# Mixture of experts: nine pieces of the shared expert kept for the gap between routing and tiles, and routed rows padded to 128 and worked as 72 pairs of halves

### Which function is being tuned?

```python
TOPK, G, E, INTER = 2, 4, 16, 128
def _L1_ffn_ref(x, gate_w, gate_b, We1, be1, We2, be2, We3, be3, ws1, bs1, ws2, bs2, ws3, bs3):
    xf = x.reshape(-1, 256)
    weights, idx = _gate(xf, gate_w, gate_b)     # softmax of 16 scores, 2 of 4 groups kept, top 2 experts
    combine = (jax.nn.one_hot(idx, E, dtype=xf.dtype) * weights[..., None]).sum(1)
    h1 = jnp.einsum('td,edi->tei', xf, We1) + be1
    h3 = jnp.einsum('td,edi->tei', xf, We3) + be3
    h = jax.nn.silu(h1) * h3
    yo = jnp.einsum('tei,eid->ted', h, We2) + be2
    y = jnp.einsum('te,ted->td', combine, yo)
    z = jax.nn.silu(xf @ ws1 + bs1) * (xf @ ws3 + bs3) @ ws2 + bs2
    return (y + z).reshape(x.shape)
...
x = x + _layernorm(_L1_ffn_ref(_layernorm(x, axis=-1), ...), axis=-1)
```

### What does the change do?

A piece of the shared expert is now a unit, numbered 0 to 47. Tables (`PE_UNTIL`, `ACT_UNTIL`, `DVE_UNTIL`) say up to which unit each engine goes at each point of a group; PE has done 39 at the end of routing. Two more run ahead of the table's transposition and the last seven ahead of the tiles. The keeping of the shared result moves from DVE, with its bias, to an ACT copy; DVE adds the bias in place between tiles, in every second iteration from 4 to 66. A tile is 128 rows, of which there are 144 at most; two are worked at once as a pair, so that there are 72 iterations. Each half has its own load, expert number, weights, silu, product and bias. A third `wx` pair, the place of the small tables, the depth of `xr` (7 to 6) and the number of id columns (4 to 8) change with it.

```diff
-TT = 2 * P
+TT = P
...
-    NT2 = (2 * B * S + NE * (TT - 1)) // TT
+    TQ = 2
+    NT2 = -(-((2 * B * S + NE * (TT - 1)) // TT) // TQ) * TQ
+    NP, TW = NT2 // TQ, TQ * TT
     REG = B * S + TT
     DUMP = NE * REG
     LEAST = 2 * B * S // TT
     NDUMP = NT2 - LEAST
     SPARE = DUMP - LEAST * TT
-    TQ = TT // P
     XB = 4
-    GW = E + XB
+    XI = XB * TQ
+    GW = E + XI
     RW = GW + 1
-    XN, YB, XR, NPS = 4, 6, 7, 4
+    XN, YB, XR, NPS = 4, 6, 6, 4
     DEEP, IB = 3, 8
-    EVERY = NT2 // (XR + 1)
+    EVERY = NP // (XR + 1)
+    UNITS = 3 * G
+    PE_UNTIL = ((2, 2, 4), (4, 5, 6), (6, 7, 8), (8, 9, 11), (11, 12, 14), (14, 14, 16), (16, 17, 18), (18, 19, 21), (21, 22, 23), (23,
+                24, 26), (26, 27, 29), (29, 29, 31), (31, 31, 33), (33, 33, 35), (35, 36, 37), (37, 38, 39))
...
     def xt_of(g):
-        return xt[:, g % 2] if g else xt_first
+        if g == 0:
+            return xt_first
+        return xt[:, g % 2] if g < 3 else sh[:, g].rearrange("p t e -> p (t e)").rearrange("p (c n) -> p c n", c=EC)
+
+    def unit(n, hidden, down):
+
+        g, part = divmod(n - 2, 3)
+        if n < 2:
+            hidden(0, n)
+        elif n == UNITS - 1:
+            down(G - 1)
+        elif part == 1:
+            down(g)
+        else:
+            hidden(g + 1, part // 2)
 
     bank = [*banks[1], *banks[2], *banks[0], *banks[3]]
...
         def load_tile(i):
             if i >= XB:
                 sp.wait_ge(tx_ready, i - XB + 1)
                 sp.wait_ge(ids_ready, i - XB + 1)
                 sp.wait_ge(weights_kept, i - XB + 1)
-            first = sp.value_load(tab_i[0:1, 0, i:i + 1], min_val=0, max_val=DUMP + (NDUMP - 1) * TT)
-            sp.dma_start(xg[:, i % XB].rearrange("p t e -> p (t e)"), tile_rows(first)).then_inc(xg_loaded[i % XB], 16)
+            for t in range(TQ):
+                first = sp.value_load(tab_i[0:1, 0, i * TQ + t:i * TQ + t + 1], min_val=0, max_val=DUMP + (NDUMP - 1) * TT)
+                sp.dma_start(xg[:, i % XB, t], tile_rows(first)).then_inc(xg_loaded[i % XB], 16)
...
-            sp.wait_ge(sh_ready, 2 * G)
-            for i in range(NT2):
+            for i in range(NP):
...
     def tensor(pe):
+        tp_user, done = None, 0
+
+        def tp_free(c):
+
+            kind, g = tp_user
+            if kind == "inputs":
+                pe.wait_ge(xt_ready, g * EC + c + 1)
+            else:
+                pe.wait_ge(sh_ready, 2 * g + c + 1)
+
...
+        def shared_until(n):
+            nonlocal done
+            for i in range(done, n):
+                unit(i, hidden, down)
+            done = n
...
         def rest():
             for g in range(G):
-                hidden(g, 0)
+                one, two, three = PE_UNTIL[g]
+                shared_until(one)
                 if g + 1 < G:
                     transposes(g + 1)
-                hidden(g, 1)
+                shared_until(two)
                 if g + 1 < G:
                     logits(g + 1)
-                down(g)
+                shared_until(three)
                 counts(g)
+            shared_until(min(done + 2, UNITS))
             tiles_and_sums()
 
         def tiles_and_sums():
             pe.wait_ge(tab_ready, 2)
             for n in range(2):
-                ins = nc.tensor.matmul(tp[0][0:1, n * P:n * P + NT2], tab[0:NT2, n:n + 1], C["ident"][0:NT2, 0:NT2], start=True, stop=True)
+                for j, w in enumerate((P, NT2 - P)):
+                    ins = nc.tensor.matmul(rt[0:1, (2 * n + j) * P:(2 * n + j) * P + w], tab[0:w, n, j:j + 1], C["ident"][0:w, 0:w], start=True, stop=True)
             ins.then_inc(tabt_ready, 1)
+            shared_until(UNITS)
             pe.wait_ge(rows_ready, 5)
-            pe.wait_ge(sh_ready, 2 * G)
 
             def turn(i):
...
-            def expert(i):
-
-                return bass.ds(pe.value_load(tab_i[0:1, 1, i:i + 1], min_val=0, max_val=NE - 1), 1)
+            def experts_of(i):
+
+                return [bass.ds(pe.value_load(tab_i[0:1, 1, i * TQ + t:i * TQ + t + 1], min_val=0, max_val=NE - 1), 1) for t in range(TQ)]
 
             def inner(i):
                 pe.wait_ge(xgt_ready, i + 1)
-                pe.wait_ge(w13_ready, i + 1)
+                pe.wait_ge(w13_ready, TQ * (i + 1))
                 if i >= DEEP:
-                    pe.wait_ge(gx_done, i - DEEP + 1)
+                    pe.wait_ge(gx_done, TQ * (i - DEEP + 1))
                 for n in range(2):
-                    for c in range(EC):
-                        ins = nc.tensor.matmul(hx[i % DEEP][:, n * TT:(n + 1) * TT], wx[i % DEEP][:, n * W3 + c * P:n * W3 + (c + 1) * P], xgt[i % DEEP][:, c],
-                                               start=(c == 0), stop=(c == EC - 1))
+                    for t in range(TQ):
+                        for c in range(EC):
+                            ins = nc.tensor.matmul(hx[i % DEEP][:, n * TW + t * TT:n * TW + (t + 1) * TT], wx[i % DEEP][t][:, n * W3 + c * P:n * W3 + (c + 1) * P],
+                                                   xgt[i % DEEP][:, c, t * TT:(t + 1) * TT], start=(c == 0), stop=(c == EC - 1))
                 ins.then_inc(hx_ready, 1)
 
             def outer(i, one):
-                pe.wait_ge(gx_done, i + 1)
+                pe.wait_ge(gx_done, TQ * (i + 1))
                 if i >= DEEP:
-                    pe.wait_ge(unweighted, i - DEEP + 1)
+                    pe.wait_ge(unweighted, TQ * (i - DEEP + 1))
                 for t in range(TQ):
-                    ins = nc.tensor.matmul(yx[i % DEEP][:, t * E:(t + 1) * E], hg[i % DEEP][:, t * P:(t + 1) * P], xw[:, one, W2:W2 + E].rearrange("p x n -> p (x n)"),
+                    ins = nc.tensor.matmul(yx[i % DEEP][:, t * E:(t + 1) * E], hg[i % DEEP][:, t * P:(t + 1) * P], xw[:, one[t], W2:W2 + E].rearrange("p x n -> p (x n)"),
                                            start=True, stop=True)
                 ins.then_inc(yx_ready, 1)
...
+        def keep(g):
+            for n in range(2):
+                act.wait_ge(y_ready, 2 * g + n + 1)
+                act.activation(sh[:, g, 2 * n:2 * n + 2], y[n][:].rearrange("p (t e) -> p t e", t=2), ACT.Copy).then_inc(sh_ready, 1)
...
         def weights(i):
             if i >= DEEP:
                 act.wait_ge(hx_ready, i - DEEP + 1)
-            e = act.value_load(tab_i[0:1, 1, i:i + 1], min_val=0, max_val=NE - 1)
-            one = xw[:, bass.ds(e, 1), 0:W2].rearrange("p a n -> p (a n)")
-            act.activation(wx[i % DEEP], one, ACT.Copy).then_inc(w13_ready, 1)
+            for t in range(TQ):
+                e = act.value_load(tab_i[0:1, 1, i * TQ + t:i * TQ + t + 1], min_val=0, max_val=NE - 1)
+                one = xw[:, bass.ds(e, 1), 0:W2].rearrange("p a n -> p (a n)")
+                act.activation(wx[i % DEEP][t], one, ACT.Copy).then_inc(w13_ready, 1)
...
+            shared_until(UNITS)
             act.wait_ge(rows_ready, 5)
...
-                act.activation(sg[i % DEEP], hx[i % DEEP][:, 0:TT], ACT.Silu, bias=xw[:, bass.ds(e, 1), BI:BI + 1].rearrange("p x n -> p (x n)")).then_inc(sx_done, 1)
+                    act.wait_ge(gx_done, TQ * (i - DEEP + 1))
+                for t in range(TQ):
+                    e = act.value_load(tab_i[0:1, 1, i * TQ + t:i * TQ + t + 1], min_val=0, max_val=NE - 1)
+                    act.activation(sg[i % DEEP][:, t * TT:(t + 1) * TT], hx[i % DEEP][:, t * TT:(t + 1) * TT], ACT.Silu,
+                                   bias=xw[:, bass.ds(e, 1), BI:BI + 1].rearrange("p x n -> p (x n)")).then_inc(sx_done, 1)
...
-        def keep(g):
-            for n in range(2):
-                v.wait_ge(y_ready, 2 * g + n + 1)
-                v.tensor_tensor(sh[:, g, 2 * n:2 * n + 2], y[n][:].rearrange("p (t e) -> p t e", t=2),
-                                bcast(C["bs2"][:].unsqueeze(1), [P, 2, E]), ALU.add).then_inc(sh_ready, 1)
...
+            shared_until(min(max(done, DVE_UNTIL[G - 1][4] + 1), UNITS))
             v.wait_ge(tabt_ready, 1)
-            v.tensor_tensor(tab_i[:, 0], tp[0][0:1, 0:NT2], dump_row[:], ALU.add).then_inc(rows_ready, 1)
-            v.tensor_copy(tab_i[:, 1], tp[0][0:1, P:P + NT2]).then_inc(rows_ready, 1)
-
-            def expert(i):
-                return bass.ds(v.value_load(tab_i[0:1, 1, i:i + 1], min_val=0, max_val=NE - 1), 1)
+            v.tensor_tensor(tab_i[:, 0], rt[0:1, 0:NT2], dump_row[:], ALU.add).then_inc(rows_ready, 1)
+            v.tensor_copy(tab_i[:, 1], rt[0:1, 2 * P:2 * P + NT2]).then_inc(rows_ready, 1)
...
             def gated(i, one):
                 v.wait_ge(hx_ready, i + 1)
-                v.wait_ge(sx_done, i + 1)
                 if i >= DEEP:
                     v.wait_ge(yx_ready, i - DEEP + 1)
-                v.scalar_tensor_tensor(out=hg[i % DEEP], in0=hx[i % DEEP][:, TT:2 * TT], scalar=part_of(one, BI + 1, BI + 2), in1=sg[i % DEEP],
-                                       op0=ALU.add, op1=ALU.mult).then_inc(gx_done, 1)
```

(105 more changed lines are left out.)

88 lines of the change are left out of this document (53 added, 35 removed).

### Where does the old version spend its time?

How to read it: one execution, slowest core, us unless ns; L and a number is a source line. 1 busy time by engine, 2 the same in 40 slices (tenths; PEclk the granted TensorE clock), 3 DMA queues, 4 the chain that set the end, 5 groups by cost and what they waited for, 6 DMA issues and landing times.

```text
span 3286.9 us, 113937 instructions
## 1 busy us (share of the span) xinstructions
PE 3147.9 (96%) x45502; PEld 2192.8 (67%) x45502; DVE 2664.1 (81%) x6020; ACT 2331.7 (71%) x5053; POOL 1772.5 (54%) x3181
## 2 busy tenths in 40 slices
PE   8999899999999999999999998999989989969988
PEld 6777466666666666666666665888878876648873
DVE  7887899999999999999999992666665668856657
ACT  5665488888888888888888886776766666635533
POOL 1350377777777777777777776111111116646762
PEclk9999799999999999999999999999999999989999
DMA  7788433333333333333333323222126225346658
GB/s 236 233 279 276 86 86 89 88 85 81 86 87 92 85 81 84 88 91 86 81 84 87 89 57 104 71 82 79 65 70 183 65 80 156 118 139 194 195 176 332
DMA packets 355896, 396.57 MB, mean 121 GB/s; under 512 B 118632, under 2 KB 267112, under 8 KB 351272
## 3 DMA queue, kind: packets, MB, share of 16 engines
q1 hardware_dynamic: 340488, 349.31, 37.0%
q0 software_dynamic: 13728, 37.83, 3.2%
q10 hardware_dynamic: 1152, 2.14, 0.2%
HBM read 230.29 MB, written 157.25 MB: 118 GB/s over the span
## 4 chain that ended last, share of the span: by engine, by line
PE 86%; DVE 6%; ACT 2%; issue 2%; POOL 1%; DMA 1%; SPq 1%; POOLq 0%; ACTq 0%; DVEq 0%
PE att_st L724 16%; PE att_pv L798 15%; PE att_ring L758 8%; PE att_ring L724 7%; PE prj_qk L572 4%; PE ffn_hp L1163 3%; PE ffn_ya L1144 3%; PE ffn_ya L1595 3%; PE ffn_hp L2255 3%; PE ffn_yo L1174 3%; PE att_ring L779 2%; PE ffn_ya L2201 2%; PE ffn_yo L1626 2%; PE ffn_tp L2179 2%; PE prj_v L553 2%
## 5 line engine op out<-in xcount | busy, mean ns | idle before, releaser
L851 ACT ACTIVATE att_p<-att_st 128x512 f32<-128x512 f32 (+3 forms) x3072 | 1306.9, 492 | 275.0 <-PE att_st L724 254.0
L939 DVE TENSOR_REDUCE att_mcol<-att_ring 128x1 f32<-128x512 f32 (+1 forms) x2048 | 1232.5, 650 | 44.7 <-PE att_ring L763 23.3
L724 PE MATMUL att_st<-att_ops_more 99*32 99x512 bf16 (+3 forms) x9216 | 694.5, 325 | 2.2 <-ACT att_p L851 1.3
L798 PE MATMUL att_pv<-att_p,att_va_more 128*32 128x512 f32 (+3 forms) x4608 | 476.1, 485 | 3.3 <-POOL att_p L925 2.6
L724 PEld LDWEIGHTS att_st<-att_ops_more 99*32 99x32 bf16 x9216 | 275.0, 96 | 196.2 <-issue 68.6
L925 POOL TENSOR_SCALAR_AFFINE_SELECT att_p<-att_p 128x512 f32<-128x512 f32 x512 | 320.4, 636 | 155.4 <-ACT att_p L851 146.0
L758 PE MATMUL att_ring<-att_ops_more 96*32 96x256 bf16 (+5 forms) x6912 | 389.1, 286 | 0.1
L724 PE MATMUL att_ring<-att_ops_more 96*32 96x512 bf16 x3072 | 322.2, 383 | 1.1 <-DMA att_va_more<-values 1.0
L763 PE MATMUL att_ring<-c_mask,c_identb 128*32 128x32 bf16 (+2 forms) x5632 | 305.5, 187 | 0.0
L758 PEld LDWEIGHTS att_ring<-att_ops_more 96*32 96x32 bf16 x6912 | 182.4, 96 | 118.5 <-issue 36.5
L724 PE MATMUL att_st<-att_ops 99*32 99x512 bf16 (+3 forms) x3072 | 235.6, 328 | 8.4 <-DMA att_ops<-att_mpart 8.4
(11 more groups left out here) (352 smaller groups left out, 7156.7 us busy)
## 6 DMA issues: line engine op xcount, KB each, us to landing
att_ops_more<-parts SPq DMA_DIRECT2D x1152, 64.0 KB, 2.9
parts<-prj_pt SPq DMA_DIRECT2D x128, 384.0 KB, 3.5
att_ops<-parts SPq DMA_DIRECT2D x384, 64.0 KB, 2.8
moe_work<-moe_rows SPq DMA_DIRECT2D x79, 261.0 KB
values<-prj_vs SPq DMA_DIRECT2D x16, 1024.0 KB, 6.5
heads<-att_ofin SPq DMA_DIRECT2D x128, 128.0 KB, 3.0
ffn_os<-heads SPq DMA_DIRECT2D x16, 1024.0 KB, 4.9
c_xw<-moe_outs SPq DMA_DIRECT2D x16, 1024.0 KB, 8.8
```

The lines of the kernel that those rows point to most:

```text
L724: ins = nc.tensor.matmul(out[row:row + VC], stationary[:, row:row + VC], moving, start=start, stop=stop, tile_position=(0, row))
L798: ins = nc.tensor.matmul(op[row:row + VC, off:GN], va[t % SL][:, a, j, :], pr[:, g % R, b, off:GN], start=(j == 0), stop=(j == HB * (half ...
L851: act.activation(pr[:, g % R, b, off:GN], stp[(t * NST + n) % NS][:, off:GN], ACT.Exp, scale=SCALE).then_inc(exp_done, 1)
L939: ins = v.tensor_reduce(to[:, h, c, i % HB if c else i:(i % HB if c else i) + 1], of[:, 0:w], AX.X, ALU.max)
```

### How fast was the old version?

| | |
|---|---|
| time, median of 3 runs | 3292.74 us (3288.71 to 3294.76) |
| profiled execution: time, span | 3288.68 us, 3286.9 us |
| granted TensorE clock over the span | 0.98 |
| PE busy | 3147.9 us (96%) |
| DVE busy | 2664.1 us (81%) |
| ACT busy | 2331.7 us (71%) |
| POOL busy | 1772.5 us (54%) |
| share of PE in the chain that ended last | 86% |

### What happened to the run time?

Slower: a run takes 0.68% more time than it did.

| | before | after |
|---|---|---|
| time, median of four runs | 3290.72 us | 3316.99 us |
| ratio to before, 95% interval | | 1.0068 [1.0056, 1.0081] |
| span of the profiled execution (the marks below are from it) | 3286.9 us | 3310.6 us |
| last slots of routing written (DVE) | 2918.6 us | 2901.7 us |
| first product of the tiles (PE) | 2947.6 us | 2942.8 us |

The change makes the kernel slower by 0.7% (the two medians are 0.8% apart). The marks of the table split the 23.7 us between the two spans: 4.8 us are won ahead of the tiles, 27.9 us are lost in them (241.8 us from the first product to the last result before, 269.7 after), and the last stage is 0.6 us longer. The stages ahead, which the change leaves alone, took 3.7 us longer in the run after: the convolution's last write came at 2698.3 us before and at 2702.0 us after.

A forecast was written before the change was run, and what follows sets the result against it. The prediction took PE (TensorE) to bound routing and tiles, idle in the gap between. From 3293 us it took 26 off routing, added 4 in the gap and took 8 off the tiles: about 3263 us, range 3238 to 3284 us.

The forecast's parts named there:

- the pair in the tiles stage: Tiles: 72 pairs at 3.2 us take 231 us, 8 us less than 79 tiles at 3.02 us.
- TensorE's own cost: Tiles: halves of 128 columns cost PE no more than before; 72 pairs would take 218 us, 21 less.
- routing with the gap behind it: Ahead of the tiles: nine units leaving routing save 26 us; fitting them in PE's idle gap delays the first tile 4 us.
- the way to the other side: Tiles: lookups and split instructions hold DVE and ACT at 3.8 us a pair, 35 us more; ends at 3310 us; slower 0.08.
- The term that was mis-sized: DVE in the tiles: 2.01 us busy plus two splits, a second lookup and shared bias, about 3.0 to 3.4 us.
- ScalarE's term: ACT in the tiles: four instructions behind lookups at 0.64 us each and the input copy make 3.15 us a pair.

### Why was the prediction wrong?

The forecast was 3263 us, faster; measured were 3316.99 us, slower by 0.7% and outside the range. It had three steps: the pair in the tiles stage, TensorE's own cost, and routing with the gap behind it. Of the 54 us between forecast and result, 36 lie in the tiles (8 us less forecast, 27.9 more measured) and 17 ahead of them (22 us less forecast, 4.8 less measured).

**The pair.** This step failed. It said that 72 pairs of halves at 3.2 us take 8 us less than 79 tiles of 256 rows, with ScalarE at 3.15 us and VectorE at 3.0 to 3.4. Measured were 3.65 us a pair, 72 of them, where a tile of 256 rows had taken 3.00 us; from the first product to the last result the stage went from 241.8 to 269.7 us. This is the main cause of the slower kernel: **VectorE's own serial iteration of 3.65 us sets the pair**, and it is that long because each pair needs two expert numbers read into registers, at the end of an iteration where no data work hides them, and products and biases in two instructions each. With VectorE reading one number a pair instead of two, and nothing else changed, the kernel took 3292.09 us, the time of before: the one extra lookup is worth 18 us (in the tiles of the profiled executions) to 25 us (between the medians), and the shortest iteration in the middle of the stage fell from 3.63 to 3.01 us, so a lookup there costs 0.6 us. With one lookup a pair on TensorE alone the kernel took 3311.38 us, still 3.66 us a pair, so TensorE's own extra lookup was not the limit, though it sat idle ahead of its products. With one lookup on all of TensorE, ScalarE and VectorE the kernel took 3281.47 us at 3.24 us a pair, and with silu, product and bias whole again besides, 3271.74 us at 3.09; the tiles took 240.0 and 228.5 us, and only the last of these is what the forecast had for the change, 231 us. These kernels use the first half's expert for both halves on the engines named; they are prices, not versions to ship.

The mechanism was named in the prediction as the way to the other side, where it was given 3.8 us a pair and a small chance (3310 us). That its time lies near the measured one is in part luck: it made the tiles 35 us longer, which were 28, and still won 18 us ahead of them, where 4.8 came. The term that was mis-sized is VectorE's: the estimate of 3.0 to 3.4 us came from busy time (2.01 us a tile) with 1.0 to 1.4 us added for the new instructions, a second lookup among them, and 3.2 was then taken as if ScalarE set the pair. Busy time leaves out register reads. In the profile after they show as 1.3 us of idle time between VectorE's small copies and its first product, which the chain of waits at the end of the stage fills with two reads of 0.30 + 0.19 us and the steps between them. ScalarE's term was right: 3.02 and 3.27 us from silu to silu where 3.15 was worked out.

The Trainium skill, page "Perfetto Trace Analysis", section "DVE / Act Engine Instruction", has the sequencer push an instruction into a wait queue and go on to the next. The trace is in keeping with it: with the two lookups moved ahead of the wait for the biases, iterations as short as 2.70 us appear. Also the Trainium skill's page "VectorE: DVE Perf Modes", section "The TRN2 errata — SBUF-src ops pay a fixed extra latency per instruction", gives an fp32 `tensor_tensor` add of N columns (N+151)/0.96 ns. By it about 0.16 us of such an add is fixed, an estimate from the page; the trace's weighting of 512 columns took 0.69 us and a bias of 256 columns 0.42 us, as that has it. The split costs less than that, as two halves overlap: they took 0.75 us together where one whole bias took 0.68. From the first product to the weighting VectorE needs 1.30 us split and 1.12 whole, 0.18 us a pair, and whole instructions on ScalarE and VectorE together gave 9.7 us over 72 pairs.

**TensorE.** The step that products of 128 columns instead of 256 cost it no more was nearly right: 16 records take 1.79 us where 8 of 256 columns took 1.73, and with other limits gone the pair ran at 3.09 us against 3.02 forecast.

**Routing and gap.** The step said 26 us off routing and 4 us back in the gap. This step failed too. Routing's last slots came 17 us earlier (20.6 us, counted from the end of the convolution, the stage ahead, whose last write came 3.7 us later in the run after), and from there to the first product it took 41 us instead of 29: 12 us back, not 4. Of 22 us expected, 4.8 came between the two traces, and 8.4 counted from the end of the convolution. The gap had been read too wide. It was taken to begin at 2910.28 us, but behind that row PE still had a `down` (the second layer of the shared expert for a group of tokens), by the timeline of PE before:

```profile
2912.89 3.72 PE L2201 MATMUL ffn_ya<-c_sw,moe_work 128*128 128x256 f32 x16 [0.90 <-DVE moe_work L2484]
...
2944.16 1.08 PE L2241 MATMUL ffn_ya<-c_ident,moe_work 128*128 128x128 f32 x4 [20.70 <-DMA moe_work<-moe_rows]
```

From 2917 to 2944.16 us it is 27 us, and the nine units are 31 us. The seven units of the shared expert that wait for the table took 30 us and not 24, from 2908.5 to 2938.5, because hidden products, silu, product and `down` wait for one another with nothing between: one `down` started after 2.6 us idle and took 5.41 us where 3.55 is usual, at a granted clock of 0.69. With all units inside routing again and the pairs as they are, the kernel took 3318.60 us, ratio 1.0092 against the changed kernel's 1.0068 with overlapping intervals, and its first product came only 2.0 us later, which is less than kernels with the same code up to there differ by (238.1 to 245.4 us from the end of the convolution, against 242.6). Without kept units the first product came 9.5 us after SP began its first load; in the changed kernel that load began at 2922.3 us, so the tiles could have started at about 2932 us, an estimate, where they started at 2942.8. The gap moves with the work: GpSimd's last scatter is issued 15 us earlier too once routing ends early, and PE's kept work becomes what the tiles wait for.

Ahead of the tiles, then, little was won, and 28 us were lost in them. What stays open is why VectorE's lookups in an earlier place, between the biases and the weighting (3307.06 us, with nothing else changed), won only 4 to 10 us of the 25 expected: eight gaps of 4.3 to 7.4 us between pairs, 17.5 us more than eight usual ones, make up the difference. In the longest TensorE waited for a load and for ScalarE's copy of it; what brings them was not isolated.

### What carries over to other kernels?

Count register reads as instructions of the engine that makes them: they show as no busy time, but one read a pair in the wrong place cost 18 to 25 us in 72 pairs. When a loop goes from one large tile to two halves, work out the serial round of each engine, with its reads and its waits for its own results, and not its busy time; and move the reads to where data work is in flight, which shortened single rounds by up to 0.9 us here. Work moved into a gap is free only up to the earliest moment at which what follows could start without it, and the gap moves with the work: here nine units, 31 us of TensorE's work, moved the start of what follows by no more than executions of the same code differ.

### What did the runs show of the hardware?

A read of one number from SBUF into a register costs VectorE about 0.6 us when nothing covers it (an iteration of 3.64 us fell to 3.01 with one less). The reads stand in the chain of waits as two pieces of 0.27 to 0.30 and 0.15 to 0.19 us, on VectorE, ScalarE and SyncE alike.

In the kernel with VectorE's lookups put earlier, TensorE was idle for 1.31 us and 1.01 us with only four transposes between; the granted clock over the next 4 us was 0.58, mostly the lower of its two levels, 1.2 and 2.4 GHz, and 16 products of 128 columns took 3.46 us, not 1.79. So 2.3 us of waiting cost another 1.7 us by the clock. The same shows ahead of the tiles of the changed kernel, where a `down` behind 2.6 us of idle time took 5.41 us at 0.69. The Trainium skill, page "TensorE: Matmul & The Clock Gate", section "What's actually happening", has these two levels, with the lower as the idle state; the rows agree.
